# Second layernorm of a transformer block: mean ahead of the output projection, deviation behind the gate and up products, nine weight places

**Profiler page.** The page is one execution under the profiler, slowest core; times in us unless marked ns, Lnnn a source line. Parts: engine busy times, 40 slices in busy tenths (PEclk is TensorE's granted clock), DMA queues, the critical chain, the costliest instruction groups (busy, mean ns, idle before and its releaser), DMA issues.

```text
span 4335.4 us, 54179 instructions; the slowest of 8 cores (4310.2 to 4335.4 us)
## 1 busy us (share of the span) xinstructions
PE 4183.9 (97%) x19168; PEld 1866.3 (43%) x19168; DVE 2721.9 (63%) x3209; ACT 591.3 (14%) x1014; POOL 288.1 (7%) x389
## 2 busy tenths in 40 slices
PE   6999999986999999999999999999989999999999
PEld 1444444432444444444444444444434444444444
DVE  6142001359777777777777677777666667676776
ACT  0000102341111111111111111111101111111111
POOL 0000000020000000000000000000000100111000
PEclk8999999997999999999999999999999999999999
DMA  7733445385444455444455444445468797787876
GB/s 127 126 59 70 77 78 88 106 270 154 132 135 139 128 137 148 136 132 140 129 135 150 136 130 143 129 135 147 139 205 197 161 224 190 194 205 177 232 194 137
DMA packets 147895, 636.25 MB, mean 147 GB/s; under 512 B 16656, under 2 KB 22960, under 8 KB 113840
## 3 DMA queue, kind: packets, MB, share of 16 engines
q0 software_dynamic: 56624, 240.18, 29.6%
q1 hardware_dynamic: 86976, 353.15, 24.4%
q10 hardware_dynamic: 4032, 39.45, 2.9%
HBM read 526.81 MB, written 173.02 MB: 161 GB/s over the span
## 4 chain that ended last, share of the span: by engine, by line
PE 89%; DMA 5%; DVE 3%; issue 2%; ACT 1%; SPq 0%; DVEq 0%; POOL 0%; ACTq 0%; POOLq 0%
PE bank L1269 48%; PE bank L1366 21%; PE bank L1104 8%; PE bank L1127 5%; PE bank L1275 2%; PE bank L1165 1%; DMA rr<-y 1%; PE bank L1202 1%; DMA op<-op_scr 1%; DMA xo<-xin 1%; DMA dstg<-dq 1%; PE bank L1090 1%; DMA x<-xin 1%; PE bank L1373 1%; PE bank L1245 1%
## 5 line engine op out<-in xcount | busy, mean ns | idle before, releaser
L1269 PE MATMUL bank<-t,wsl 128*128 128x512 bf16 x5504 | 1246.5, 380 | 6.7 <-DVE t L603 4.8
L1366 PE MATMUL bank<-op,dsl 128*128 128x512 bf16 x4816 | 1062.9, 382 | 27.5 <-DVE out L791 14.6
L1269 PE MATMUL bank<-b,wsl 128*128 128x512 bf16 x4128 | 920.4, 379 | 0.9 <-ACT s L978 0.9
L1269 PEld LDWEIGHTS bank<-t,wsl 128*128 128x128 bf16 x5504 | 538.9, 98 | 658.5 <-issue 11.2
L1366 PEld LDWEIGHTS bank<-op,dsl 128*128 128x128 bf16 x4816 | 472.9, 98 | 606.3 <-issue 46.9
L1269 PEld LDWEIGHTS bank<-b,wsl 128*128 128x128 bf16 x4128 | 404.2, 98 | 489.0 <-issue 2.9
L445 DVE SCALAR_TENSOR_TENSOR wsl<-stg,sz 128x2048 bf16<-128x2048 uint16 x258 | 581.9, 2282 | 0.5 <-PE bank L1275 0.5
L1104 PE MATMUL bank<-x,w_bf 128*128 128x512 bf16 x1536 | 358.7, 389 | 21.8 <-DVE x L403 16.6
L493 DVE TENSOR_TENSOR wsl<-wsl,wsl 128x2048 bf16<-128x2048 bf16 x86 | 105.4, 1225 | 367.9 <-PE bank L1275 367.9
L663 DVE SCALAR_TENSOR_TENSOR dsl<-dstg,ds 128x1408 bf16<-128x1408 uint16 (+2 forms) x240 | 296.8, 1269 | 17.0 <-DMA dstg<-dq 17.0
L1036 ACT ACTIVATE out<-bank 128x512 f32<-128x512 f32 x256 | 152.5, 597 | 956.4 <-PE bank L1366 904.2
(11 more groups left out here) (142 smaller groups left out, 2866.0 us busy)
## 6 DMA issues: line engine op xcount, KB each, us to landing
stg<-guq SPq DMA_DIRECT2D x172, 1024.0 KB, 6.9
dstg<-dq SPq DMA_DIRECT2D x96, 704.0 KB, 7.7
y<-out POOLq DMA_DIRECT2D x128, 512.0 KB, 6.6
op_scr<-hao POOLq DMA_DIRECT2D x43, 1024.0 KB, 11.5
hs_scr<-hao POOLq DMA_DIRECT2D x84, 512.0 KB, 7.7
w_bf<-wqkv POOLq DMA_DIRECT2D x40, 1024.0 KB, 9.4
op<-op_scr ACTq DMA_DIRECT2D x21, 1408.0 KB, 12.8
sz<-gusz SPq DMA_DIRECT2D x86, 256.0 KB, 3.4
```

Of the source, the lines that this page charges most:

```text
L1269: last = e.matmul(out=bank[:], lhsT=wslot(m, u)[:, j * 128:(j + 1) * 128], rhs=b[:, j * 512:(j + 1) * 512], start=(start and j == 0), stop ...
L1366: last = e.matmul(out=bank[:], lhsT=dslot(m, u)[:, j * 128:(j + 1) * 128], rhs=b[:, j * 512:(j + 1) * 512], start=(start and j == 0), stop ...
```

**Old kernel.**

- time, 3 runs: 4336.87, 4400.76, 4732.43 us (median 4400.76)
- the profiled execution: 4337.22 us, span of its slowest core 4335.4 us
- TensorE busy: 4183.9 us, 97% of the span
- VectorE busy: 2721.9 us, 63%
- ScalarE busy: 591.3 us, 14%
- chain that ended last: PE 89%, DMA 5%, DVE 3%, issue 2%, ACT 1%
- granted TensorE clock, mean of the cores: 0.981 to 0.983
- PE busy by 40 slices, tenths: 6999999986999999999999999999989999999999

**Computes.**

```python
H, D, I, GROUP = 4096, 1024, 11008, 128          # x: (4, 2048, H)
def layernorm(x): return (x - mean(x)) / sqrt(var(x) + 1e-5)
def attn(x):                                     # one head of width D
    q, k, v = split(x @ Wqkv + bqkv)
    return softmax(q @ k.T / sqrt(D)) @ v @ Wo + bo
def dequant(q, scales, zeros):                   # q: integers 0 to 15
    return (q - zeros[group]) * scales[group]    # groups of 128 inputs
def ffn(x):
    h = silu(x @ dequant(gate).T) * (x @ dequant(up).T)
    return h @ dequant(down).T
x = x + attn(layernorm(x))
x = x + ffn(layernorm(x))
```

**Patch.** The mean of the residual is formed ahead of the projection. The first layernorm's mean of `x` is stored to a scratch tensor and loaded again; VectorE sums `Wo` and `bo` over their 4096 outputs during attention, and 18 matmuls with these row sums (in two bfloat16 parts) against the attention output give the mean of the new part (`mean_sums`, `new_mean`). Each result of the projection is evicted as before, and a second VectorE operation subtracts the mean straight into b11 to b22. ScalarE squares that, TensorE sums the squares alone, and ScalarE and VectorE make the reciprocal deviation. The rows are not loaded again. The group sums of tile 0 are spread over steps 40 to 55. The reciprocal deviation (`by_rstd`) multiplies the gate and up blocks: eight VectorE operations of 128x512 for each pair of steps m. `xo` has six buffers in place of four, two of them loaded earlier. The weights pass through nine places by a table. In the start of down, the second step's weights are loaded after the last `v_h` in place of after the last gate/up product.

```diff
@@ SyncE
+            for c in range(2):
+                e.wait_ge(a_mu, c + 1)
+                e.dma_start(out=d_mu[c], in_=s_mut[:]).then_inc(st_mu, 16)
+            e.wait_ge(t_sc, 4)
+            e.wait_ge(st_mu, 32)
+            for c in range(2):
+                e.dma_start(out=s_mu[c][:], in_=d_mu[c]).then_inc(ld_mu, 16)
+            load_xo(0)
+            load_xo(1)
             e.wait_ge(t_pv, 16)
-            for n in range(4):
+            for n in range(2, NXO):
                 load_xo(n)
             load_weights(0)
-            for n in range(4, 2 * NHC):
+            for n in range(NXO, 2 * NHC):
                 load_xo(n)
-                if n == 24:
+                if n == 40:
                     load_weights(1)
-                if n >= 36:
-                    load_rr(n - 36)
-            for m in range(28, 2 * NHC):
-                load_rr(m)
...
                 if m == 1:
-                    e.wait_ge(t_p, T_ALL)
+                    e.wait_ge(v_h, 4 * NPR)
@@ VectorE, attention
+            def wo_rows(jg):
+                e.wait_ge(ld_wo[jg], 16)
+                e.reduce_sum(out=s_wsp[:, 8 * jg:8 * (jg + 1)],
+                             in_=s_wo[:, jg * 4096:(jg + 1) * 4096].rearrange("p (j d c) -> p d j c", j=4, d=8),
+                             axis=AX.XY).then_inc(v_ws, 1)
...
-            ot_out(7)
+                for jg in ((), (0,), (1,), (2,), (3,), (4, 5), (6, 7), ())[qt]:
+                    wo_rows(jg)
+            wo_row()
@@ VectorE, projection
+            def new_mean(t):
+                e.wait_ge(t_mu, t + 1)
+                e.wait_ge(ld_mu, 32)
+                e.scalar_tensor_tensor(out=s_mu[t][:], in0=bk[5 - t][:], scalar=1.0 / H, in1=s_mu[t][:],
+                                       op0=ALU.mult, op1=ALU.add).then_inc(v_mu, 1)
+            def rstd(t):
+                e.wait_ge(a_l2, t + 1)
+                e.reciprocal(out=s_r[t][:], in_=s_r[t][:]).then_inc(v_l2, 1)
...
+                xn = ((s_b11, s_b21), (s_b12, s_b22))[t][j // 16]
+                e.tensor_sub(out=xn[:, (j % 16) * 512:(j % 16 + 1) * 512], in0=s_r1c[n % 4][:],
+                             in1=s_mu[t][:]).then_inc(v_n2, 1)
...
+                if n == 37:
+                    rstd(0)
+                if n in (50, 53):
+                    e.wait_ge(v_n2, 48)
+                    sum_t(s_t1, s_b12, s_b11, (n - 50) // 3)
@@ VectorE, gate and up
+            def by_rstd(out, in_, t):
+                e.tensor_tensor(out=out[:], in0=in_[:], in1=s_r[t][:], op=ALU.mult).then_inc(v_rg, 1)
...
                 add_c11(m)
-                if m % 2 == 1:
-                    e.wait_ge(v_c, 3 * m + 1)
-                    gated(m // 2, 0, s_s1[1], s_sg11, 1)
+                e.wait_ge(v_c, 3 * m + 1)
+                if m % 2 == 0:
+                    by_rstd(s_s1[0], s_s1[0], 0)
+                else:
+                    gated(pr, 0, s_s1[1], s_sg11, 1)
@@ ScalarE
-                e.activation(out=s_r1b[n % 4][:], in_=s_r1c[n % 4][:], func=AF.Identity, bias=0.0,
-                             scale=1.0).then_inc(a_rb, 1)
-                e.activation(out=s_r1q[n % 4][:], in_=s_r1c[n % 4][:], func=AF.Square, bias=0.0,
-                             scale=1.0).then_inc(a_rb, 1)
+                e.activation(out=s_r1q[n % 4][:], in_=xn[:, (j % 16) * 512:(j % 16 + 1) * 512], func=AF.Square,
+                             bias=0.0, scale=1.0).then_inc(a_sq, 1)
@@ TensorE, projection
+            mean_sums(0)
             e.wait_ge(a_x, 32)
-            e.wait_ge(a_o, 16)
-            e.wait_ge(v_ot, 8)
             for n in range(2 * NHC):
                 t, j = n // NHC, n % NHC
+                if n == 1:
+                    e.wait_ge(v_ot, 7)
+                    o_transposes(7)
+                if n == NHC:
+                    mean_sums(1)
...
-                if n >= 2:
-                    ln2_sums(n - 2)
+                if n >= 3:
+                    square_sums(n - 3)
+                if 40 <= n < 56:
+                    group_sums(0, 2 * (n - 40), 2 * (n - 39))
...
-            e.wait_ge(v_n2, NHC)
-            e.wait_ge(v_l2, 3)
-            e.wait_ge(ld_grp, 32)
-            group_sums(0, s_b11, s_b21, bk[6])
-            e.wait_ge(v_r1, 2 * NHC)
+            e.wait_ge(v_n2, 2 * NHC)
+            e.wait_ge(a_l2, 2)
+            group_sums(1, 0, NHC)
             a0(0)
-            e.wait_ge(v_l2, 6)
-            group_sums(1, s_b12, s_b22, bk[7])
             b1(0)
```

More of the change, by code:

```diff
@@ L45 @@
 U_A11, U_A12, U_A22, U_S1, U_S3, U_S2, U_S4 = range(7)
-NSLOT = 11
+NSLOT = 9
 def pos(k, m):
@@ L67 @@
 NPL = 10
+NXO = 6
 OPS = ("b11", "t3", "t2", "b21", "t1", "b22", "t4")
@@ L173, in build_nc @@
         s_wo = at("wo_bf", 64, NHC * NDC * 128, BF16)
-        s_xo = [at(f"xo{i}", 16 + 2 * i, 512, F32) for i in range(4)]
+        s_xo = [at(f"xo{i}", (201.5, 203.5, 16, 18, 20, 22)[i], 512, F32) for i in range(NXO)]
         s_r1c = [at(f"r1c{i}", 24 + 2 * i, 512, F32) for i in range(4)]
[L177 to L182, removed]
+        s_r1q = [at(f"r1q{i}", 152 + i, 512, BF16) for i in range(4)]
+        s_mu = [at(f"mu{i}", 192 + 2 * i, 512, F32) for i in range(2)]
+        s_mh = at("wo_mean_hi", 196, 9 * 128, BF16)
+        s_ml = at("wo_mean_lo", 198.25, 9 * 128, BF16)
+        s_wsp = at("wo_rows", 200.5, 64, F32)
+        s_ws = at("wo_row", 200.75, 9, F32)
+        s_r = [at(f"rstd{i}", 148 + 2 * i, 512, F32) for i in range(2)]
         s_xh1 = at("xg_hi1", 201.5, 512, BF16)
@@ L206, in build_nc @@
         s_op = [at(f"op{i}", 11 * i, 11 * 512, BF16) for i in range(NPL)]
[L207 to L210, removed]
+        s_xdd = [at(f"xdd_{k}", 110 + k, 512, BF16) for k in range(2)]
+        s_xd1, s_xd2 = ([at(f"{n}_{k}", 114.75 + 4 * (3 + 2 * i + k), 512, BF16) for k in range(2)]
+                        for i, n in enumerate(("xd1", "xd2")))
+        s_dsl = [at(f"dsl{i}", 112 + 4 * i, 11 * 128, BF16) for i in range(NSLOT)]
+        s_dst = [[at(f"dstg{k}_{i}", (160, 148)[k] + 5.5 * i, 22 * 128, U16) for i in range(2)] for k in range(2)]
         s_d21 = at("d21", 171, 11 * 128, BF16)
@@ L216, in build_nc @@
         s_dbw = [at(f"dbw{i}", 202 + i, 512, BF16) for i in range(2)]
-        s_dt = at("dt", 158, 256, F32)
-        s_gd = at("gd_sb", 158, 6 * 128, BF16)
+        s_dt = at("dt", 122.75, 256, F32)
+        s_gd = [at(f"gd_sb{k}", 114.75 + 4 * k, 3 * 128, BF16) for k in range(2)]
         s_hs = at("hs", 198, TOK, F32)
@@ L251, in build_nc @@
         st_y = [sems(f"st_y{i}_", 2) for i in range(2)]
-        def wslot(m, u):
[L254 to L260, removed]
+        slots = [{U_A11: 4, U_A12: 5, U_A22: 6, U_S1: 7, U_S3: 8, U_S2: 3, U_S4: 2}]
+        for m in range(1, NM + ND):
+            a = slots[m - 1]
+            b = slots[m - 2] if m >= 2 else {U_S4: 0, U_A22: 1}
+            slots.append({U_A11: a[U_A11], U_A12: b[U_S4], U_A22: b[U_A22], U_S1: a[U_S3],
+                          U_S3: a[U_S2], U_S2: a[U_A12], U_S4: a[U_S1]})
+        before = {U_A11: ("a0", 1), U_A12: ("a5", 2), U_A22: ("c6", 2), U_S1: ("c3", 1),
+                  U_S3: ("a2", 1), U_S2: ("b1", 1), U_S4: ("a4", 1)}
+        def wslot(m, u):
+            return s_wsl[slots[m][u]]
         T_ALL = pos("c6", NM - 1)
         def dslot(m, u):
[L265 to L271, removed]
+            return s_dsl[slots[NM + m][u]]
         def operand(m, name):
@@ L363, in prog_sync @@
                     e.wait_ge(t_p, T_ALL)
-                    e.dma_start(out=s_gd[:], in_=d_gd).then_inc(ld_gd, 16)
+                    for k in range(2):
+                        e.dma_start(out=s_gd[k][:], in_=d_gd[:, k * 384:(k + 1) * 384]).then_inc(ld_gd, 16)
                 if m in HSM:
@@ L427, in ot_out, with wo_row @@
                                 op=ALU.add).then_inc(v_ot, 1)
+            def wo_rows(jg):
[3 more added lines that the diff above has]
+                             axis=AX.XY).then_inc(v_ws, 1)
+            def wo_row():
+                e.reduce_sum(out=s_ws[:, 8:9], in_=s_bo[:], axis=AX.X).then_inc(v_ws, 1)
+                e.wait_ge(v_ws, 9)
+                e.reduce_sum(out=s_ws[:, 0:8], in_=s_wsp[:].rearrange("p (j d) -> p d j", j=8),
+                             axis=AX.X).then_inc(v_ws, 1)
+                e.wait_ge(v_ws, 10)
+                row = s_ws[:].unsqueeze(2).to_broadcast([128, 9, 128])
+                hi = s_mh[:].rearrange("p (d c) -> p d c", d=9)
+                e.tensor_copy(out=hi, in_=row).then_inc(v_ws, 1)
+                e.wait_ge(v_ws, 11)
+                e.tensor_tensor(out=s_ml[:].rearrange("p (d c) -> p d c", d=9), in0=row, in1=hi,
+                                op=ALU.subtract).then_inc(v_ws, 1)
+            def new_mean(t):
[3 more added lines that the diff above has]
+                                       op0=ALU.mult, op1=ALU.add).then_inc(v_mu, 1)
             e.wait_ge(ld_bias, 32)
@@ L452, in slot_free @@
             def slot_free(m, u):
```

(177 more changed lines are left out.)

109 lines of the change are left out of this document (48 added, 61 removed).

**Outcome.** The kernel now needs 1.6% less time.

The median of four runs is 4285.16 us (4263.7 to 4438.33), beside 4382.15 us (4336.87 to 4732.43) for the kernel before on the same chip; the ratio is 0.984, 95% interval 0.9802 to 0.9878: 1.6% faster. The two longest executions, 4438.33 us (one die's cores at a granted clock of 0.94 to 0.95) and 4732.43 us, count in the medians and not in the ratio.

The account below looks back on a forecast made before the run. TensorE was taken to bound the kernel except around the second layernorm, where VectorE sets the pace. 4337 us minus 93 in reach, plus 26 that stay and 5 for attention and down, gave 4275 us, range 4252 to 4306.

Parts of the forecast that it names:

- VectorE sets the pace: Around the second layernorm, 980 to 1060 us: VectorE, 69.8 of 80 us busy, bounds the kernel at a granted clock of 0.68.
- What stays lost: Between attention and gate and up: 26 us of waits and low clock remain after the change.
- 93 us in reach: Around the second layernorm: 87 us lost to waits and granted clock, plus 6 us for net 28 fewer matmuls.
- waits of TensorE in the projection: In the projection, where weight tiles are made between evictions: 5 us of waits stay.
- first steps of gate and up: At the start of gate and up, VectorE still has to make activation sums and weights: 7 us stay.
- waits for `xo` 4 us: Behind the second weight load: 4 us of waits for the residual input stay.
- the end of the projection and for low clock: At the projection's end 5 us stay, and 5 us of low clock around the remaining waits.
- the first wait of 14 us: First wait for `xo`, 14 us in the chain: falls mostly away, with two tiles earlier and six in flight.
- four more multiplications a step: In gate and up: about 0.68 us each bring VectorE from 18.4 to 21.1 us per 24.8 us step; TensorE should not wait.
- the strongest way to the other side: In gate and up: VectorE holds up TensorE 1 us in each of 86 steps, 4361 us; no separate chance given.
- Eight reductions of `Wo`: In attention: eight longer reductions go into idle time and cost 2 us.
- The start of down: At the start of down, behind a 21.43 us load that begins later: costs 3 us.

**Why the time came out near the forecast, and which steps were off.**

The forecast was 4275 us, between 4252 and 4306, or 0.986 of 4337 us. The measured median is 4285.16 us and the ratio of the kernels 0.984 (0.9802 to 0.9878), so the direction and about the size came out. The account of what bound the second layernorm did not: VectorE was not its one limit, and the losses that were to stay were sized too high.

**The main cause.** The change takes the second pass over the residual rows out of the stretch between attention and gate and up, both its VectorE work and its reload through memory, and moves what is left of it beside the eviction. On the median core that stretch went from 270.6 to 193.2 us, 77.4 us less, and nothing else gained: the stage of gate and up took 2124.6 and 2125.7 us. Some 53 us of it lie between the last eviction of the projection and the first gate and up result (101.0 to 48.2 us), some 26 us in the projection (170.4 to 144.8 us). Left out of the kernel before, the multiplications and the reloads together brought the stretch to 234.9 us, 35.7 us less; the 20 us of subtractions that were left behind the statistics and now run beside the evictions, and 11 us from earlier loads of the residual input `xo`, are most of the rest, the first read from the trace and the second run by itself. With the multiplications put back alone into the kernel after, as one pass behind the projection, TensorE waited 43.45 us for VectorE and the stretch took 230.0 us.

**"VectorE sets the pace" failed.** This is the step that failed. The forecast read VectorE's 69.8 busy us of 80, between 980 and 1060 us, as the one limit, and named the reload only as something that goes with it. Without the multiplications, half of VectorE's work in the pass, the stretch was only 10.5 us shorter (260.1 us), since the subtraction then waited for the reload, 1.12 us a row, and waits for `xo` in the projection doubled. Without the reloads it was 16.7 us shorter (253.9 us), with VectorE at 1.20 us a row and never idle. Without both it was 35.7 us shorter, more than the 27.2 us of the sum. There were two limits side by side; the forecast came out right because the change removes both. That part is luck: a change that had removed the multiplications alone would have been forecast much too high, as the expectation of 20 to 35 us for leaving them out was.

**What stays lost was over-estimated.** The forecast had 93 us in reach and 26 us of it left in waits, 67 us net. Measured were 77.4 us, so about 16 us stayed, 10 us less than the forecast's term. Item by item on core 0: waits of TensorE in the projection 5 us, measured 5.6 us (for the squares); first steps of gate and up 7 us, measured 4.7 us; waits for `xo` 4 us, measured 3.3 us on VectorE and none that TensorE felt directly. All losses of TensorE together are 14 us of 193 us, at a granted clock of 0.98, so some 4 us are left for the end of the projection and for low clock: the 10 us for these two were the ones set too high.

**The loads of `xo`.** The forecast said that the first wait of 14 us falls mostly away. The 14 us were the length of the transfer; what VectorE waited for it was 7.29 us on core 0 (8.71 us on core 2) before, and 0.92 us after on core 0. All waits of VectorE for `xo` went from 18.6 to 2.7 us (medians). With four buffers, no early loads and the old place of the weight load put back alone, the stretch took 204.2 us, 11.0 us more, one seventh of the gain. So the wait did fall away, but its size had been misread.

**Gate and up.** The forecast said that four more multiplications a step would not hold up TensorE, and named as the strongest way to the other side that they would, by 1 us in each of 86 steps. VectorE went from 444 to 506 us busy in 600, and the 85 steps took 1.1 us longer in all. Right. The 62 us more are 2.6 us a step of 25.0 us, where four times 0.68 had been 2.7. The Trainium skill's page VectorE: DVE Perf Modes, section on the TRN2 errata, gives 691 ns for a float32 add of 512 elements. This trace agrees: the adds into `s2` have medians of 692 ns after and 683 ns before.

**Attention and the start of down.** Eight reductions of `Wo` were to cost attention 2 us: its last product came at 819.1 instead of 816.8 us. Two of them take 8.73 us, 4.37 us for 4096 bfloat16 elements. The Trainium skill's page VectorE: DVE Perf Modes, in the section on the perf-mode tier table, has `tensor_reduce` at its basic rate for bfloat16 and float32 alike; the trace agrees, since 4096 elements at 0.96 an ns, the page's clock, would be 4.27 us by estimate. The start of down was to cost 3 us; the gap between the two stages went from 33.2 to 34.0 us.

**What the forecast had no term for.** In the profiled execution two cores of eight got a granted clock of 0.81 for about 100 us of down while their TensorE was busy (100 and 99 of 100 us), and the slowest took 1114.0 us for down instead of 1064.8 us. This put the execution at 4299.38 us beside 4263.7 and 4270.95 us. Nothing points to the change: the kernel after with old `xo` loads, and with multiplications put back, took 1069.7 and 1069.2 us for down (1067.4 before), with the same nine places and the same start of down. Why these two cores were held back stays open.

**What to carry to other kernels.**

Where an engine is 87% busy and its idle time ends on a transfer, ask what a row costs each of the two (the engine, the transfer) alone: if the numbers lie close (here 1.20 and 1.12 us), removing either brings a third or a half of what removing both does. A scale that is the same for all features of a token can be applied behind a linear product, where the engine has idle time (here 2.6 us of work more in each step of 25.0 us cost 1.1 us over 85 steps), and its statistics then no longer stand in front of TensorE. Price a run of like operations by the distance of their starts in the trace and not by their durations.

**What the runs showed of the hardware.**

- Back-to-back VectorE operations of 128x512 last 0.68 to 0.69 us but start 0.60 us apart: 64 of them took 38.62 us and 20 took 12.12 us. Both estimates by durations (44 us for the pass, 1.37 us for a row) were too high by this.
- After 43.45 us without work, at a granted clock of 0.51, TensorE restarted at 0.39 us a matmul (16 in 6.24 us) instead of 0.2155, yet the multiplications put back cost only 36.8 us in the end. Part of the difference is work of VectorE, done inside the wait, for which TensorE had waited 3.8 us later.
- A granted clock of 0.81 on two cores of one die, with TensorE 99 to 100% busy, for some 100 us (3200 to 3300), while the other two cores of that die, just as busy, had 1.00; seen in one profiled execution.
